# DLRM tower on one core: tile 13's layers ahead of the last gathered lots, and the last stores and loads of pairs shared by SyncE and ScalarE

## The chip, the cores and the metric

The kernel runs on 1 core of one Trainium2 chip. The metric is the time of one execution on the device in microseconds (us). All times of single instructions come from one profiled execution of the kernel before.

## The reference

For each of 2048 samples there are 128 dense features and 26 table ids. Each id picks a row of 128 values of its table. The dense row and the 26 table rows are 27 vectors of 128; all 351 inner products between two different ones of them, together with the dense features (twice), feed three layers:

```python
e = jnp.stack([tbl_0[ids[:, 0]], ..., tbl_25[ids[:, 25]]], axis=1)      # 2048 x 26 x 128
sd = jnp.einsum('bfd,bd->bf', e, dense)
ss = jnp.einsum('bfd,bgd->bfg', e, e)
pairs = ss[:, iu, ju]                                                  # iu < ju
h = jnp.concatenate([dense, sd, pairs, dense], axis=1)                 # 2048 x 607
h = jnp.maximum(h @ W_top1 + b_top1, 0.0)                              # 607 x 512
h = jnp.maximum(h @ W_top2 + b_top2, 0.0)                              # 512 x 256
y = h @ W_top3                                                         # 256 x 1
```

## The kernel before, in words

The samples are cut into 16 tiles (`TILES`) of 128, two tiles making a unit. Everything is float32. For a tile the work goes through these stages.

- **Rows of tables.** Nine tables (`CHOICE`) are held in SBUF and their rows are picked by one-hot matmuls (`select`, L543 and L545), with the one-hot parts made by VectorE (L386). The other 17 rows of each sample are gathered: GpSimd issues 17 indirect DMAs for each tile (L365), 272 in all, each 128 rows of 512 bytes into `rows`. They are grouped in five lots of 4, 4, 4, 4 and 1 (`lots`, L49).
- **Transposes.** TensorE turns each lot when its gathers have landed (`transpose_lot`, L550, matmuls at L556), and ScalarE copies it into `eT` (`copy_lot`, L468).
- **Products.** When all five lots of tile T are in `eT`, TensorE forms all inner products of the tile in four batches of 16 matmuls (`multiply`, L574), in two PSUM buffers. The copies to `gram` are ScalarE's (L497), and from tile 13 on those of batches 1 and 3 are VectorE's (L402, `SHARED_FROM`).
- **Reordering through DRAM.** SyncE stores `gram` to `gram_dram` with four DMAs (`store`, L276, DMA at L283), one for each of `QUAD` = 4 interleaved parts, in runs of 128 bytes. When all four have landed it loads the pairs back, transposed by address, with the four DMAs of `LOADS` (`bring_back`, L286, DMA at L292), of 26, 91, 117 and 117 rows of 512 bytes. Both functions issue their DMAs one after the other from SyncE's queue.
- **Layers.** Seven pieces (`PIECES`) of a tile: pieces 0 to 3 are layer 1 (2 records at L591 for the dense part, 6 at L596 for the pairs), 4 and 5 are layer 2 (8 records each at L602), 6 is layer 3 (L607). Each float32 matmul has two records. VectorE finishes each piece (L415, L418, L421). Two PSUM banks are shared in turn, so piece p waits until VectorE has done piece p - 2; pieces 4 and 6 also wait for the piece just before them.

The order is written out by hand. TensorE, ScalarE and VectorE each run the steps s = 1 to 16, with slots m = 0 to 7 in each step. In step s TensorE forms the products of tile s - 1 (batches 0 and 1 in slot 0, 2 and 3 in slot 2), turns the lots of tile s (five lots in slots 0, 2, 3, 5 and 6: `LOT_AT`), does its share of the one-hot picking, and does the pieces of layers that `PIECE_AT` (L107 to L112) lists for that slot, in this order inside a slot. The layers of tile T come in step T + 2, piece p in slot p + 1; those of tile 14 come all seven in slot 7 of step 16, and those of tile 15 after the last step (L632). So in step 15, the last with gathered lots (tile 15's), slots 1 to 7 hold one piece each of tile 13, and the last products start in slot 0 of step 16. In step 15 there is no one-hot picking left.

The end of the kernel is one chain: the last gather of tile 15 lands, its lot is turned and copied, the products of tile 15 are formed and copied, stored, loaded back as pairs, and the layers of tile 15 follow. While tile 15's pairs travel, TensorE does the layers of tile 14 and the dense matmuls of piece 0 of tile 15 (L591 stands ahead of the wait at L594).

Of the kernel before, what the change touches and what calls it, by code (L numbers as in the profile page):

```python
# [12 lines left out]
P = 128  # L13
TABLES = 26
FIELDS = TABLES + 1
COLS = FIELDS - 1
# [3 lines left out]
TILES = 16  # L20
UNITS = TILES // 2
UNIT = 2 * P
QUAD = 4
GROUPS = P // QUAD
BATCH = 8
BATCHES = GROUPS // BATCH

PAIR = 2
HALF = P // 2
# [19 lines left out]
def lots(T):  # L49

    return [list(range(f, min(f + 4, gathered(T) + 1))) for f in range(1, gathered(T) + 1, 4)]
# [22 lines left out]
L1, L2 = 4, 2  # L74
PIECES = L1 + L2 + 1
# [4 lines left out]
def cells_before(u, w):  # L80

    return min(PER_UNIT[u] * CELLS, PER_UNIT[u] * CELLS * w // WINDOW)
# [7 lines left out]
def window_of(s, m):  # L90

    return (s + 1) // 2, m + SLOTS * ((s + 1) % 2)


def lots_at(s, m):

    return [n for n, at in enumerate(LOT_AT[len(lots(s))]) if at == m] if s < TILES else []


def batches_at(m):  # L100

    return {0: (0, 1), 2: (2, 3)}.get(m, ())
# [2 lines left out]


PIECE_AT = {}  # L107
for _T in range(TILES - 2):
    for _p in range(PIECES):
        PIECE_AT.setdefault((_T + 2, _p + 1), []).append((_T, _p))  # L110
for _p in range(PIECES):
    PIECE_AT.setdefault((TILES, SLOTS - 1), []).append((TILES - 2, _p))  # L112

# [5 lines left out]
def pair_loads():  # L119

    loads, at = [], 0
    for f in range(FIELDS - 1):
        width, c, row = run_width(f), at // PC, at % PC
        assert row + width <= PC
        if loads and loads[-1][2:4] == [width, c]:
            loads[-1][1] += 1
        else:
            loads.append([f, 1, width, c, row])
        at += width
    assert at == PAIRS  # L130
    return loads


LOADS = pair_loads()
# [19 lines left out]
def dlrm_tower(nc, xT_in, ids_rows, ids_cols, tables, W_top1, b_top1, W_top2, b_top2, W_top3, out):  # L154
# [4 lines left out]
    gram_dram = nc.dram_tensor("gram_dram", [TILES, FIELDS * COLS, P], F32, kind="Internal").ap()  # L159

    with ExitStack() as ctx:
        def sb(name, shape, dt=F32):
            return ctx.enter_context(nc.sbuf_tensor(name, shape, dt))
# [4 lines left out]
        def sem(name):  # L168
            return ctx.enter_context(nc.semaphore(name))
# [11 lines left out]
        gram = sb("gram", [P, 2, PAIR, COLS, GROUPS])  # L181
        xT = sb("xT", [P, X_RING, UNIT])
        pairs = sb("pairs", [P, 2, CHUNKS, UNIT])
# [43 lines left out]
        products_out = [sem("products_out_dve"), sem("products_out_act")]  # L227
        gram_stored = [sem(f"gram_stored{i}") for i in range(2)]
        pairs_in = [sem(f"pairs_in{i}") for i in range(4)]
        layer_ready = sem("layer_ready")  # L230
# [4 lines left out]
        def copier(T, m):  # L235

            return 0 if T >= SHARED_FROM and m % 2 else 1

        def copied(who, T, m):

            last = T * BATCHES + m
            return sum(copier(n // BATCHES, n % BATCHES) == who for n in range(last + 1))

        def stored(T):

            return 16 * QUAD * (T // 2 + 1)
# [4 lines left out]
        def _(sp):  # L251
# [24 lines left out]
            def store(T):  # L276
                for who in range(2):
                    if copied(who, T, BATCHES - 1):
                        sp.wait_ge(products_out[who], copied(who, T, BATCHES - 1))
                cells = gram_dram[T].rearrange("(f g) (i q) -> i f g q", g=COLS, i=QUAD)  # L280
                for i in range(QUAD):
                    at = HALF * (i // PAIR) + FIELDS * (i % PAIR)
                    sp.dma_start(cells[i], gram[at:at + FIELDS, T % 2, i % PAIR, :, :])\  # L283
                      .then_inc(gram_stored[T % 2], 16)

            def bring_back(T):  # L286
                u = T // 2
                if T >= 4:
                    sp.wait_ge(layer_ready, PIECES * (T - 4) + L1)
                sp.wait_ge(gram_stored[T % 2], stored(T))  # L290
                for f0, fields, width, c, row in LOADS:
                    sp.dma_start(pairs[row:row + fields * width, u % 2, c, (T % 2) * P:(T % 2 + 1) * P],  # L292
                                 gram_dram[T][f0 * FIELDS:f0 * FIELDS + max(width, fields * FIELDS), :]
                                 .rearrange("(f w) s -> f w s", f=fields)[:, 0:width])\
                      .then_inc(pairs_in[T % 4], 16)
# [155 lines left out]
        @block.scalar  # L451
        def _(act):
            def upper_part(k):
                act.wait_ge(raw_in[k], 32)
                nc.scalar.copy(table_hi[0:CP, k, :, :].rearrange("p c d -> p (c d)"), raws[k % RAWS][0:CP, :])\
                  .then_inc(table_hi_ready, 1)

            def free(T):

                if T >= ET_RING:  # L460
                    act.wait_ge(products_ready, BATCHES * (T - ET_RING + 1))

            def copy_lot(T, n):
                L, f0, k = FIRST_LOT[T] + n, lots(T)[n][0], len(lots(T)[n])
                if n == 0:
                    free(T)
                act.wait_ge(lots_turned, L + 1)
                nc.scalar.copy(eT[:, T % ET_RING, :, :, f0:f0 + k].rearrange("p q i f -> p i q f"),  # L468
                               turned[L % 2][:, 0:k, :].rearrange("p f (i q) -> p i q f", i=QUAD))\
                  .then_inc(lots_out, 1)  # L470

            def copy_chosen(u, k):

                i, t = FIRST_SPREAD[u] + k, 2 * u % ET_RING
                if k == 0:
                    free(2 * u + 1)
                act.wait_ge(parts_used, TABLE_PARTS * (i + 1))
                nc.scalar.copy(eT[:, t:t + 2, :, :, FIELDS - 1 - k].rearrange("p t q i -> p t i q"),  # L478
                               chosen_ps[i % 2][:, 0:UNIT].rearrange("p (t i q) -> p t i q", t=2, i=QUAD))\
                  .then_inc(chosen_out, 1)  # L480

            def copy_dense(u):
                t = 2 * u % ET_RING
                act.wait_ge(x_in[u % X_RING], 16 * (u // X_RING + 1))
                free(2 * u + 1)
                nc.scalar.copy(eT[:, t:t + 2, :, :, 0].rearrange("p t q i -> p t i q"),  # L486
                               xT[:, u % X_RING, :].rearrange("p (t i q) -> p t i q", t=2, i=QUAD))\
                  .then_inc(dense_filled, 1)

            def copy_products(T, m):  # L490
                at = T * BATCHES + m
                if T == 0 and m == 0:
                    act.wait_ge(table_lo_ready, NS)
                if m < 2 and T >= 2:
                    act.wait_ge(gram_stored[T % 2], stored(T - 2))
                act.wait_ge(products_ready, at + 1)
                nc.scalar.copy(  # L497
                    gram[0:USED, T % 2, :, :, m * BATCH:(m + 1) * BATCH].rearrange("p i g k -> p k (i g)"),
                    product[m % 2][0:USED, 0:BATCH * PAIR * COLS].rearrange("p (k c) -> p k c", k=BATCH))\
                  .then_inc(products_out[1], 1)  # L500

            upper_part(0)
            upper_part(1)
            for k in range(PER_UNIT[0]):
                if k + 2 < NS:
                    upper_part(k + 2)
                copy_chosen(0, k)
                if k in EARLY_LOTS:
                    copy_lot(0, EARLY_LOTS[k])
            copy_dense(0)  # L510

            for s in range(1, TILES + 1):
                for m in range(SLOTS):
                    for n in batches_at(m):
                        if copier(s - 1, n) == 1:
                            copy_products(s - 1, n)
                    for n in lots_at(s, m):
                        copy_lot(s, n)
                    u, w = window_of(s, m)
                    if u < UNITS and w < WINDOW:  # L520
                        for k in range(cells_before(u, w) // CELLS, cells_before(u, w + 1) // CELLS):
                            copy_chosen(u, k)
                    if s % 2 == 1 and m == 1 and u < UNITS:
                        copy_dense(u)

        @block.tensor
        def _(pe):
# [135 lines left out]
```

## Time and profile before

| What | Value |
| --- | --- |
| median of 3 runs | 377.62 us |
| the 3 runs | 377.48, 377.62, 379.87 us |
| the profiled execution's own time | 380.66 us |
| its span in the profile | 378.9 us |
| what lies around the span | 1.76 us |
| busy in the span: PE, PEld, POOL, DVE, ACT | 339.5, 327.8, 261.5, 223.9, 152.3 us |
| mean granted TensorE clock | 0.977 |

PE is TensorE's matmuls, PEld its weight loads, DVE VectorE, ACT ScalarE, POOL GpSimd, SP SyncE; SPq is the DMA queue of SyncE. A granted clock of 1.0 is 2.4 GHz and one of 0.5 is 1.2 GHz. Idle time of an engine stands in square brackets with what ended it. The profiled execution took 3.04 us more than the median of the runs.

### The profile page before, as it was taken

To read this page: it belongs to the slowest core of one execution; us is meant where nothing else is said; L and a number is where in the kernel's file an instruction comes from. 1 tells how busy PE (TensorE), PEld (TensorE's weight loads), DVE (VectorE), ACT (ScalarE), POOL (GpSimd) and SP (SyncE) were. 2 spreads that over 40 slices of the span, in tenths; PEclk is the share of its full clock that TensorE was granted. 3 is DMA by queue.
4 is the path that set the end of the run, shared out by engine and by line. 5 is a ranking of instruction groups with operands and counts; after the bars stand their busy time and mean duration, and the time that the engine had idled before them with its cause. 6 is when DMAs were issued, how large, how long until landed. Compare 5 with 4: busy or idle time off the path is not lost.

```text
span 378.9 us, 10475 instructions
## 1 busy us (share of the span) xinstructions
PE 339.5 (90%) x4312; PEld 327.8 (87%) x4312; DVE 223.9 (59%) x705; ACT 152.3 (40%) x228; POOL 261.5 (69%) x279
## 2 busy tenths in 40 slices
PE   2776798899999999999999999999999989978856
PEld 1665698899999999999999999999998989967856
DVE  1999867455765756664756575576556476531312
ACT  2355465325353544445452625353434424331100
POOL 5777777777777777777777777777777777774000
PEclk9999999899999999999999999999999999996988
DMA  7999786455535654465545454565454542524110
GB/s 181 223 233 226 186 204 130 112 104 107 119 99 111 135 103 118 102 122 116 117 100 118 107 126 93 112 129 109 107 107 110 106 118 55 112 59 91 27 34 1
DMA packets 75924, 44.22 MB, mean 117 GB/s; under 512 B 53298, under 2 KB 69794, under 8 KB 75878
## 3 DMA queue, kind: packets, MB, share of 16 engines
q1 hardware_dynamic: 67174, 25.72, 32.3%
q0 software_dynamic: 8704, 17.84, 19.7%
q8 instruction: 34, 0.56, 0.6%
q14 instruction: 12, 0.10, 0.1%
HBM read 37.78 MB, written 5.76 MB: 115 GB/s over the span
## 4 chain that ended last, share of the span: by engine, by line
PE 57%; POOL 15%; DMA 11%; issue 6%; SPq 5%; DVE 3%; ACT 2%; POOLq 0%; ACTq 0%
POOL rows L365 15%; PE chosen_ps L543 11%; PE chosen_ps L545 11%; PE product L574 10%; PE layer_ps L596 9%; PE turned L556 7%; PE layer_ps L602 6%; PE layer_ps L591 3%; DMA gram<-in_tbl 3%; DMA rows<-in_tbl,ids 3%; DMA eT<-in_tbl 3%; SPq L283 2%; DMA gram_dram<-gram 2%; DVE onehot L386 2%; DMA pairs<-gram_dram 2%
## 5 line engine op out<-in xcount | busy, mean ns | idle before, releaser
L365 POOL DMA_INDIRECT rows<-in_tbl,ids x272 | 260.7, 958 | 84.5 <-issue 76.8
L386 DVE TENSOR_SCALAR onehot<-ids_spread,row_of 128x256 fp32r<-128x256 int32 x576 | 179.1, 378 | 15.3 <-PE chosen_ps L545 14.0
L543 PE MATMUL chosen_ps<-onehot,table_hi 125*128 125x256 f32 x576 | 153.0, 301 | 15.9 <-DVE onehot L386 15.9
L545 PE MATMUL chosen_ps<-onehot,table_lo 125*128 125x256 f32 x576 | 143.8, 285 | 0.0
L543 PEld LDWEIGHTS chosen_ps<-onehot,table_hi 125*128 125x128 f32 x576 | 110.9, 193 | 19.6 <-issue 9.9
L545 PEld LDWEIGHTS chosen_ps<-onehot,table_lo 125*128 125x128 f32 x576 | 111.2, 193 | 0.0
L468 ACT COPY eT<-turned 128x512 f32<-128x512 f32 (+1 forms) x80 | 51.4, 643 | 76.4 <-PE turned L556 74.7
L497 ACT COPY gram<-product 118x416 f32<-118x416 f32 x58 | 50.2, 913 | 60.5 <-PE product L574 58.1
L415 DVE TENSOR_SCALAR h1T<-layer_ps,b 128x128 f32<-128x128 f32 x64 | 22.5, 351 | 86.5 <-PE layer_ps L596 83.7
L478 ACT COPY eT<-chosen_ps 128x256 f32<-128x256 f32 x72 | 46.0, 638 | 43.9 <-PE chosen_ps L545 43.6
L596 PE MATMUL layer_ps<-pairs,w1p 117*128 117x128 f32 x384 | 57.2, 288 | 5.8 <-DMA pairs<-gram_dram 5.8
L574 PE MATMUL product<-eT 128*54 128x52 f32 x2048 | 58.9, 216 | 1.5 <-ACT eT L486 1.3
L574 PEld LDWEIGHTS product<-eT 128*54 128x54 f32 x2048 | 54.9, 132 | 4.0 <-issue 1.5
L596 PEld LDWEIGHTS layer_ps<-pairs,w1p 117*128 117x128 f32 x384 | 51.6, 204 | 6.2 <-DMA pairs<-gram_dram 6.2
L556 PE MATMUL turned<-ident,rows 128*128 128x128 f32 x272 | 46.3, 287 | 5.9 <-DMA rows<-in_tbl,ids 5.8
L556 PEld LDWEIGHTS turned<-ident,rows 128*128 128x128 f32 x272 | 31.4, 145 | 9.0 <-DMA rows<-in_tbl,ids 7.3
L602 PE MATMUL layer_ps<-h1T,w 128*128 128x128 f32 x256 | 33.9, 277 | 1.1 <-DVE h1T L415 1.1
L602 PEld LDWEIGHTS layer_ps<-h1T,w 128*128 128x128 f32 x256 | 31.7, 194 | 1.4 <-DVE h1T L415 1.4
L418 DVE TENSOR_SCALAR h2T<-layer_ps,b 128x128 f32<-128x128 f32 x32 | 11.2, 349 | 30.1 <-PE layer_ps L602 29.9
L591 PE MATMUL layer_ps<-xT,w1d 128*128 128x128 f32 x128 | 26.1, 287 | 0.0
L591 PEld LDWEIGHTS layer_ps<-xT,w1d 128*128 128x128 f32 x128 | 21.1, 203 | 0.1
L607 PEld LDWEIGHTS layer_ps<-w,h2T 128*128 128x128 f32 x64 | 8.4, 191 | 7.0 <-DVE h2T L418 7.0
(20 smaller groups left out, 49.5 us busy)
## 6 DMA issues: line engine op xcount, KB each, us to landing
ids_spread<-in_ids_rows SPq DMA_DIRECT2D x72, 128.0 KB
gram_dram<-gram SPq DMA_DIRECT2D x64, 87.8 KB
rows<-in_tbl,ids POOLq DMA_INDIRECT x272, 3.3
eT<-in_tbl SPq DMA_DIRECT2D x6, 448.0 KB
pairs<-gram_dram SPq DMA_DIRECT2D x32, 58.5 KB
gram<-in_tbl SPq DMA_DIRECT2D x3, 448.0 KB
xT<-in_xT SPq DMA_DIRECT2D x8, 128.0 KB, 6.2
pairs<-gram_dram SPq DMA_DIRECT2D x16, 45.5 KB
```

The source lines that it names most:

```text
L365: nc.gpsimd.indirect_dma_start(out=rows[:, at % ROWS_RING, :], out_offset=None, in_=tables[TABLE_OF[f]], in_offset=bass.IndirectOffsetOnAx ...
L386: made = nc.vector.tensor_scalar(onehot[:, at % PARTS_RING, j, :], ids_spread[:, i % IDS_RING, :], row_of[:, c:c + 1], None, ALU.is_equal)
L468: nc.scalar.copy(eT[:, T % ET_RING, :, :, f0:f0 + k].rearrange("p q i f -> p i q f"), turned[L % 2][:, 0:k, :].rearrange("p f (i q) -> p i ...
L478: nc.scalar.copy(eT[:, t:t + 2, :, :, FIELDS - 1 - k].rearrange("p t q i -> p t i q"), chosen_ps[i % 2][:, 0:UNIT].rearrange("p (t i q) -> ...
L497: nc.scalar.copy(gram[0:USED, T % 2, :, :, m * BATCH:(m + 1) * BATCH].rearrange("p i g k -> p k (i g)"), product[m % 2][0:USED, 0:BATCH * ...
L543: nc.tensor.matmul(chosen_ps[i % 2][:, 0:UNIT], table_hi[0:CP, k, c, :], hot, start=(c == 0), stop=False)
L545: last = nc.tensor.matmul(chosen_ps[i % 2][:, 0:UNIT], table_lo[0:CP, k, c, :], hot, start=False, stop=(c == CELLS - 1))
L556: last = nc.tensor.transpose(turned[L % 2][:, k, :], rows[:, (FIRST_ROW[T] + f - 1) % ROWS_RING, :], ident[:, :])
L574: last = nc.tensor.matmul(product[m % 2][half * HALF:half * HALF + PAIR * FIELDS, k * PAIR * COLS:(k + 1) * PAIR * COLS], eT[:, T % ET_RIN ...
L591: nc.tensor.matmul(bank[:, 0:P], w1d[:, p * P:(p + 1) * P], xT[:, u % X_RING, first:first + P], start=True, stop=False)
L596: last = nc.tensor.matmul(bank[:, 0:P], w1p[0:PC, c, p * P:(p + 1) * P], pairs[0:PC, u % 2, c, first:first + P], start=False, stop=(c == C ...
L602: last = nc.tensor.matmul(bank[:, 0:P], w2[:, c, (p - L1) * P:(p - L1 + 1) * P], h1T[:, c, first:first + P], start=(c == 0), stop=(c == L1 ...
```

## The change

In step 15 two pieces of tile 13's layers share each of the slots 1, 2 and 3 (pieces 0 and 1, 2 and 3, 4 and 5), and piece 6 stands in slot 4; slots 5, 6 and 7 hold none. Inside a slot the pieces still stand behind the lots. TensorE and VectorE both take their order from this table.

For tile 15 alone SyncE issues the first two of the four stores and loads 0 and 2 of `LOADS` (26 and 117 rows). ScalarE issues the other two stores and loads 1 and 3 (91 and 117 rows), at the end of its program, in `finish_products`. Each of the two waits for both engines' copies before its stores, and for all four stores before its loads.

```diff
-for _T in range(TILES - 2):
+for _T in range(TILES - 3):
     for _p in range(PIECES):
         PIECE_AT.setdefault((_T + 2, _p + 1), []).append((_T, _p))
+
+for _p, _m in enumerate([1, 1, 2, 2, 3, 3, 4]):
+    PIECE_AT.setdefault((TILES - 1, _m), []).append((TILES - 3, _p))
 for _p in range(PIECES):
     PIECE_AT.setdefault((TILES, SLOTS - 1), []).append((TILES - 2, _p))
@@ store
-                for i in range(QUAD):
+                for i in range(QUAD if T < TILES - 1 else QUAD // 2):
@@ bring_back
-                for f0, fields, width, c, row in LOADS:
+                for f0, fields, width, c, row in LOADS if T < TILES - 1 else LOADS[0::2]:
@@ scalar
+            def finish_products():
+
+                T = TILES - 1
+                act.wait_ge(products_out[0], copied(0, T, BATCHES - 1))
+                act.wait_ge(products_out[1], copied(1, T, BATCHES - 1))
+                cells = gram_dram[T].rearrange("(f g) (i q) -> i f g q", g=COLS, i=QUAD)
+                for i in range(QUAD // 2, QUAD):
+                    at = HALF * (i // PAIR) + FIELDS * (i % PAIR)
+                    act.dma_start(cells[i], gram[at:at + FIELDS, T % 2, i % PAIR, :, :])\
+                       .then_inc(gram_stored[T % 2], 16)
+                act.wait_ge(layer_ready, PIECES * (T - 4) + L1)
+                act.wait_ge(gram_stored[T % 2], stored(T))
+                for f0, fields, width, c, row in LOADS[1::2]:
+                    act.dma_start(pairs[row:row + fields * width, T // 2 % 2, c, T % 2 * P:(T % 2 + 1) * P],
+                                  gram_dram[T][f0 * FIELDS:f0 * FIELDS + max(width, fields * FIELDS), :]
+                                  .rearrange("(f w) s -> f w s", f=fields)[:, 0:width])\
+                       .then_inc(pairs_in[T % 4], 16)
...
                     if s % 2 == 1 and m == 1 and u < UNITS:
                         copy_dense(u)
+            finish_products()
```

## Rows read from the trace of the kernel before

**Rows 1.** The page: busy time by engine, and the granted clock in 40 slices.
```profile
PE 339.5 (90%) x4312; PEld 327.8 (87%) x4312; DVE 223.9 (59%) x705; ACT 152.3 (40%) x228; POOL 261.5 (69%) x279
PEclk9999999899999999999999999999999999996988
L365 POOL DMA_INDIRECT rows<-in_tbl,ids x272 | 260.7, 958 | 84.5 <-issue 76.8
```

**Rows 2.** The chain that ended last, from 320 us: start, length, what.
```profile
339.61 2.97 DMA rows<-in_tbl,ids
...
356.39 0.78 SPq L283
...
358.85 3.20 DMA gram_dram<-gram
...
362.11 0.31 SPq L292
...
364.08 2.50 DMA pairs<-gram_dram
...
366.63 1.65 PE layer_ps L596 x6
```

**Rows 3.** The timeline of TensorE around step 15: start, length, instruction, [idle before].
```profile
335.62 1.81 PE L574 MATMUL product<-eT 128*54 128x52 f32 x64
...
342.62 1.12 PE L556 MATMUL turned<-ident,rows 128*128 128x128 f32 x4 [3.71 <-DMA rows<-in_tbl,ids]
...
345.66 1.49 PE L596 MATMUL layer_ps<-pairs,w1p 117*128 117x128 f32 x6
...
347.18 0.72 PEld L556 LDWEIGHTS turned<-ident,rows 128*128 128x128 f32 x4 [0.33 <-DMA rows<-in_tbl,ids]
...
349.21 0.14 PEld L556 LDWEIGHTS turned<-ident,rows 128*128 128x128 f32 x1
...
351.02 0.58 PE L607 MATMUL layer_ps<-w,h2T 128*128 128x1 f32 x4 [0.54 <-DVE h2T L418]
...
351.52 1.81 PE L574 MATMUL product<-eT 128*54 128x52 f32 x64
```

**Rows 4.** The timeline of GpSimd: the last two gathers.
```profile
344.61 0.94 POOL L365 DMA_INDIRECT rows<-in_tbl,ids  x1 [0.30 <-issue]
345.86 0.94 POOL L365 DMA_INDIRECT rows<-in_tbl,ids  x1 [0.31 <-issue]
```

**Rows 5.** The timeline of ScalarE: the last two copies of lots.
```profile
348.34 0.67 ACT L468 COPY eT<-turned 128x512 f32<-128x512 f32 x1 [3.90 <-PE turned L556]
349.62 0.40 ACT L468 COPY eT<-turned 128x128 f32<-128x128 f32 x1 [0.62 <-PE turned L556]
```

**Rows 6.** The issue durations of the stores and the loads, of all tiles.
```profile
L283 SPq DMA_DIRECT2D gram_dram<-gram x64: 770/802/3535, 52.4 to 358.8; - x64
L292 SPq DMA_DIRECT2D pairs<-gram_dram x64: 314/740/802, 61.7 to 364.1; - x64
```

**Rows 7.** Windows in the stores of tiles 14 and 15: busy by engine, clock, DMA, GB/s.
```profile
340.50:341.20 0.70, 0.00 (x0) 0.00 (x0) 0.00 (x0) 0.00 (x0) 0.39 (x2) 1.00 0.78 121
358.00:361.00 3.00, 2.46 (x22) 2.30 (x22) 0.79 (x3) 0.00 (x0) 0.00 (x0) 1.00 0.70 107
```

**Rows 8.** Windows of two pauses of TensorE and of layer 1 at either clock.
```profile
338.90:342.62 3.72, 0.01 (x1) 0.00 (x1) 0.35 (x1) 0.00 (x0) 2.81 (x4) 0.91 0.55 105
363.21:366.63 3.42, 0.00 (x0) 0.00 (x1) 0.00 (x0) 0.00 (x0) 0.00 (x0) 0.88 0.18 50
366.63:372.66 6.03, 6.03 (x28) 6.03 (x29) 1.05 (x3) 0.00 (x0) 0.00 (x0) 0.50 0.00 0
355.37:359.20 3.83, 3.83 (x36) 3.64 (x32) 1.94 (x4) 0.15 (x1) 0.00 (x0) 1.00 0.26 42
```

**Rows 9.** An earlier fall of the clock: timeline of TensorE, and a window.
```profile
67.47 0.94 PE L596 MATMUL layer_ps<-pairs,w1p 117*128 117x128 f32 x6 [2.40 <-DMA pairs<-gram_dram]
68.34 2.80 PE L574 MATMUL product<-eT 128*54 128x52 f32 x64
```
```profile
69.00:71.00 2.00, 2.00 (x46) 1.97 (x43) 2.00 (x8) 0.90 (x1) 1.70 (x2) 0.50 0.24 66
```

## The prediction

> **What bounds the kernel now.** I read the page first. TensorE is busy for 90% of the span and GpSimd for 69%, yet GpSimd is the pacemaker: its 272 gathers take 958 ns each and most of its idle time is "issue", time in which it waits for nothing [rows 1]. At 1.25 us a gather [rows 4] 17 gathers take 21.2 us a tile, and TensorE keeps up by filling its waits with other work. Nothing in the change touches GpSimd's instructions, so the last gather starts at 345.86 as before, and only what follows can change. Next I read the chain of waits from 320 us: it runs along the gathers, then through the turned lots, the products, four stores, four loads and the layers of tile 15 [rows 2]. Third, the timeline of TensorE in step 15: it stands idle for 3.71 us before lot 2 (342.62), and then works almost without a pause, at half the clock, on lot 2, pieces 2 and 3, lot 3, pieces 4 and 5 around lot 4, and piece 6; the last products start at 351.52 [rows 3]. The reader is to see that this work is late, not the gathers: lot 4 was copied by 349.62 + 0.40 = 350.02 [rows 5], and the products start 1.50 later because pieces 5 and 6 stand ahead of them. Last, the windows of the clock: TensorE's pause of 3.42 before the last layers brings the clock down, and 28 records of layer 1 then take 6.03 us where 36 take 3.83 at 2.4 GHz [rows 8].
>
> **Part 1, the order in step 15.** No instruction is added or removed. Pieces 1, 2 and 3 move ahead of the wait for lot 2. Piece 1 delays batches 2 and 3 of tile 14 by one piece, 0.9 (3.83 us for 36 records, 8 to a piece [rows 8]), from 335.62 to 336.5 [rows 3]; this puts off tile 14's stores and loads by 0.9, which nothing on the path needs before 353. Pieces 2 and 3 are then done by about 340.6, at 2.4 GHz, inside the old idle time. Behind lot 2 stand pieces 4, 5 and 6 (two of about 1 us, VectorE's turn, and 0.58), over by 346.3; lot 3 lands at 347.15 (just before the weight load of 347.18 [rows 3]), which is 2.54 after its last gather started at 344.61 [rows 4]. So lot 4 and the products find TensorE free. Lot 4 lands, by lot 3's 2.54, at 345.86 + 2.54 = 348.40. ScalarE has lot 3's copy until 348.34 + 0.67 = 349.01 if the clock is as low as now; lot 4's copy of 0.40 ends at 349.41 [rows 5], and the products start at about 349.45. Against 351.52 that is **-2.1**. Bounds: with lot 3's copy done earlier, 348.40 plus the 0.81 from lot 4's weight load (349.21) to its copy's end (350.02), plus 0.05, is 349.26, a gain of 2.3. In the other direction lot 4's landing is seen only as "by 349.21", 3.35 after its gather started; then the gain is 1.45. The reason for such a delay would be tile 14's loads, which shift onto this gather; the gather at 339.61, with tile 14's stores under it, took 2.97 [rows 2]. I take lot 3's value, as its traffic is nearest. VectorE and ScalarE have idle time in step 15, so the changed order costs them nothing.
>
> **Part 2, the last stores.** Now four issues of about 0.82 start one after another, the last at 358.85, 2.46 after the first, and it lands 3.20 later, at 362.05 [rows 2, 6]. Two queues start the last pair at +0.82. If a store landed 3.20 after its issue as before, the gain would be 1.64. But bytes must move: 4 x 89.9 kB = 359 kB went at 107 GB/s here, with issues one by one, and the most that stores alone reached in tile 14, when they had queued up, was 121 GB/s [rows 7]. 359/107 is 3.36 us, 359/121 is 2.97: a gain of 0.4. The window in tile 14 is the nearest thing to two queues at once, so I take **-0.5**, ends 0 and 1.64. The price of an issue on ScalarE is not in the trace; I take SyncE's median of 0.80, and the ends are its 0.77 and 3.54 [rows 6].
> The Trainium skill (DMA: Bandwidth & Descriptors, "Issuing engines are not separate DMA queues") says that transfers issued by several engines interleave on the same 16 DMA engines, so that only the issuing sequencer's time is saved. By that rule the store gives the 0.4 of the measured rates; without it, 1.64.
>
> **Part 3, the last loads.** Their first issue follows the stores' landing by 0.06, and the last starts at 364.08, 2.03 after it, landing 2.50 later [rows 2]. With two queues the last load (ScalarE's second) starts after one issue of 0.78 and its gap, at +0.88. In 364 to 366 the DMA engines are mostly idle (the pause in rows 8 shows a share of 0.18), so here the issue is the price: 1.15 less, and 0.05 back for two loads that now overlap: **-1.1**, ends 0.7 and 1.2. The wait of ScalarE has nothing queued behind it; its program ends there.
>
> **Part 4, the clock.** Two effects, opposite in sign. (a) TensorE now has four pauses between 340.6 and 349.45: about 2.0 before lot 2, 0.5, 0.9, 0.8, and 0.6 before the products. The clock fell in or behind pauses of 3.72 and 3.42 [rows 8], and also behind one of only 2.40, where the products that followed took 2.80 for 64 records instead of 1.81 [rows 3, 9]. If it falls just ahead of the last products, both pairs of batches take 1.0 longer: +2.0. I give this one half: **+1.0**. (b) The pause before the last layers shrinks. TensorE ends tile 14's layers at 363.21 [rows 8] less 2.1, and the pairs arrive at 366.59 less 2.1, 0.5 and 1.1; the pause is 3.4 - 1.6 = 1.8. The low stretch now costs, by the windows: 28 records at 3.83/36 would take 3.0, and took 6.03, so 3.0 lost. A pause of 1.8 with one of 0.5 just ahead can still bring the clock down. Besides, the median run lies 3.04 under the profiled one, and a low stretch is the likeliest thing to differ between two executions of one program; so much of the 3.0 may be missing there already. I credit **-0.5**, ends 0 and -3.0.
>
> **The sum.** -2.1 - 0.5 - 1.1 + 1.0 - 0.5 = -3.2. Against the profiled execution's own 380.66 (span 378.9 and 1.76 around it) this gives 377.5; against the median of the runs, 377.62, it gives **374.4**.
>
> **The rivals.**
> - A, the stores go as fast as they are issued. For it: at 107 GB/s they were paced by an issue of 0.82. Against it: 121 GB/s at best in tile 14. Sum with 1.64: -4.3, 373.3. Chance 0.16.
> - B, the clock stays at 2.4 GHz through the last products and the last layers. For it: a pause half as long. Against it: the fall behind 2.40 in rows 9. The other terms give -3.7, the clock -1.5 to -3.0: 370.9 to 372.4, about 371.7. Chance 0.15.
> - C, the clock falls ahead of the last products and again before the last layers. For it: the many pauses of part 4. Sum: -3.7 + 2.0 = -1.7, 375.9. Chance 0.15.
> - D, the change doesn't do what it says in step 15: tile 14's later loads delay the last gather, so that lot 4 comes as late as TensorE reached it before. The term is 1.45 instead of 2.1: 375.1. Chance 0.08.
> - E, slower: ScalarE's DMA issues are dear. The place is `finish_products`. At SyncE's longest issue, 3.54, the last store starts at +3.58 instead of 2.46 (+1.1), and the last load at +3.64 instead of 2.03 (+1.6); with -2.1 and +0.5 that is +1.1, 378.7. It decides from about 3.0 us an issue. Against it: of 64 stores the median is 0.80 [rows 6]. Chance 0.04.
>
> **How the numbers follow.** The forecast has 0.42. The range holds C, D, A and most of B; outside are E and the outer parts of B: 371.4 to 377.2. A measurement of this kernel can tell about 1% from no change; 1% is 3.8 us, so "faster by over 1%" means below 373.8: B whole, three quarters of A, a fifth of the forecast's own spread, 0.35. Slower by over 1% needs E with still longer issues: 0.02. Within 1%: 0.63.
>
> **What would show it.** In the changed profile: no piece between lot 2's landing and the last products but 4, 5 and 6; the last products start 3.4 to 3.8 after the last gather's start (5.66 now); from the last copy's end to the landing of the stores 5.2 (5.7 now) with about 120 GB/s under it; from there to the first L596 of tile 15, 3.4 (4.6 now); a pause of about 1.8 ahead of it. Part 1 is wrong if lot 4 waits longer than 3.0 for its gather, part 2 if the stores' rate is well above 121 GB/s or ScalarE's issue well above 0.8, part 4 by the clock in the windows of the last products and of the last layers.

## The result, and the profile of the changed kernel

The changed kernel took 376.6 us (median of 18 runs, 374.25 to 378.88) against 378.61 us for the kernel before (18 runs, 377.13 to 380.45). The ratio is 0.9946, with a 95% interval of 0.9925 to 0.9967: 2.0 us faster, between 1.2 and 2.8. The forecast was 3.2 us and 374.4. The direction and the range held, the size of the gain did not. Of the 2.2 us between 374.4 and 376.6, 1.0 comes from the start: the three runs that the forecast started from had a median 1.0 us lower than all 18. The other 1.2 is the gain that was forecast too large.

The page of the changed kernel: the span, busy time by engine, the granted clock, and a DMA queue that the kernel before did not have (packets, MB, share).

```profile
span 376.2 us, 10477 instructions
PE 338.0 (90%) x4312; PEld 325.8 (87%) x4312; DVE 225.4 (60%) x705; ACT 152.3 (40%) x228; POOL 260.7 (69%) x279
PEclk9999999999999999999999999999999999998788
...
q10 hardware_dynamic: 1646, 0.29, 0.5%
```

The timeline of TensorE and the chain of waits show the end of the program. These lines answer to [rows 2 to 4]; L578 is the transpose, L624 layer 2, L629 layer 3, L596 the products, L618 layer 1 on the pairs. The second fence is the chain.

```profile
341.58 0.66 PE L578 MATMUL turned<-ident,rows 128*128 128x128 f32 x4 [1.70 <-DMA rows<-in_tbl,ids]
342.08 1.95 PE L624 MATMUL layer_ps<-h1T,w 128*128 128x128 f32 x16
...
344.56 0.58 PE L629 MATMUL layer_ps<-w,h2T 128*128 128x1 f32 x4 [0.54 <-DVE h2T L421]
...
346.31 1.11 PE L578 MATMUL turned<-ident,rows 128*128 128x128 f32 x4 [1.17 <-DMA rows<-in_tbl,ids]
...
347.64 0.48 PE L578 MATMUL turned<-ident,rows 128*128 128x128 f32 x1 [0.22 <-DMA rows<-in_tbl,ids]
348.60 5.39 PE L596 MATMUL product<-eT 128*54 128x52 f32 x128 [0.48 <-ACT eT L471]
```
```profile
344.99 2.61 DMA rows<-in_tbl,ids
...
348.60 5.39 PE product L596 x128
...
361.48 2.54 DMA pairs<-gram_dram
...
364.06 1.65 PE layer_ps L618 x6
```

The change does in step 15 what it says. Pieces 4, 5 and 6 are over at 345.1, before lot 3, and lot 4 is turned as soon as it lands. But the products now take 5.39 us in one stretch, as TensorE is slow in most of it. Windows of the changed kernel (length, busy time of PE, PEld, DVE, ACT and POOL, clock, DMA share, GB/s), the first in the last products, the second in the last stores, the third in the pause ahead of tile 15's layers, the fourth in those layers:

```profile
348.60:352.90 4.30, 4.30 (x92) 4.30 (x94) 0.87 (x1) 0.88 (x1) 0.00 (x0) 0.50 0.05 12
356.50:359.70 3.20, 2.66 (x24) 2.50 (x23) 0.94 (x3) 0.00 (x0) 0.00 (x0) 1.00 0.76 108
361.76:364.06 2.30, 0.00 (x0) 0.00 (x0) 0.00 (x0) 0.00 (x0) 0.00 (x0) 0.80 0.25 74
364.06:369.90 5.84, 5.84 (x27) 5.84 (x28) 1.05 (x3) 0.00 (x0) 0.00 (x0) 0.50 0.00 0
```

The clock is at 1.2 GHz in both the last products and the last layers; before, of these two only the last layers had it [rows 8], and the products took 1.81 for 64 records [rows 3]. The pause ahead of the last layers was 2.30, where the forecast had 1.8. The stores' bytes went at 108 GB/s, as before with one queue (107 [rows 7]). The issues of the two queues:

```profile
354.95 1.59 SPq L286 DMA_DIRECT2D gram_dram<-gram  x2
354.95 2.44 ACTq L513 DMA_DIRECT2D gram_dram<-gram  x2
...
360.66 1.14 SPq L295 DMA_DIRECT2D pairs<-gram_dram  x2
360.67 1.59 ACTq L518 DMA_DIRECT2D pairs<-gram_dram  x2
```

The four issues are over 2.44 after the first began, where SyncE alone took 3.28; and yet the stores land as late after the last copy as before. The whole tail, stage by stage from the start of the last gather, in the profiles of before and after (the last column is what the forecast had):

| Stage | before | after | difference | forecast |
| --- | --- | --- | --- | --- |
| last gather's start to the last products' start | 5.66 | 3.61 | -2.05 | -2.1 |
| to the end of the last copy to `gram` | 4.84 | 6.32 | +1.48 | +1.0 |
| to the loads' first issue (four stores landed) | 5.75 | 5.74 | 0.0 | -0.5 |
| to the first L596 (L618) of tile 15 | 4.52 | 3.40 | -1.12 | -1.1 |
| to the last result of VectorE | 10.34 | 10.29 | -0.05 | -0.5 |
| to the end of the span | 1.93 | 1.85 | -0.08 | 0 |
| sum | 33.04 | 31.21 | -1.83 | -3.2 |

The sum of -1.83 lies inside the interval of the runs. The rest of the difference between the spans, 0.87, is that the last gather started at 344.99 instead of 345.86. No edit explains that: in the 18 profiles of this document the last gather starts anywhere from 343.57 to 347.35, yet the first gather of tile 15 always starts 19.96 to 20.06 before it, so the scatter is there before step 15's new order begins.

One profile is not every execution. The mean granted clock of the changed kernel's 18 runs goes from 0.973 to 0.994. The seven runs at 0.985 and above took 374.25 to 375.93, the eleven at 0.982 and below 376.11 to 378.88. The profile is one of the eleven (0.982), so what it shows of the low clock is more than some executions have.

### The profile page after: what moved, and what is told of

The parts are those of the page before. It is cut to its first block, busy times and chain, and to the rows that moved or that the text cites. A ratio compares the mean times of both kernels' runs of the same rounds, so it can differ in the third digit from the quotient of the medians.

```text
span 376.2 us, 10477 instructions
## 1 busy us (share of the span) xinstructions
PE 338.0 (90%) x4312; PEld 325.8 (87%) x4312; DVE 225.4 (60%) x705; ACT 152.3 (40%) x228; POOL 260.7 (69%) x279
## 3 DMA queue, kind: packets, MB, share of 16 engines
HBM read 37.78 MB, written 5.76 MB: 116 GB/s over the span
## 4 chain that ended last, share of the span: by engine, by line
PE 61%; DMA 12%; POOL 11%; DVE 6%; issue 5%; SPq 2%; ACT 1%; POOLq 0%; DVEq 0%; ACTq 0%
PE chosen_ps L565 12%; PE chosen_ps L567 12%; POOL rows L368 11%; PE product L596 11%; PE layer_ps L618 10%; PE turned L578 7%; PE layer_ps L624 6%; DMA rows<-in_tbl,ids 5%; DMA eT<-in_tbl 4%; DVE onehot L389 4%; PE layer_ps L613 3%; DMA pairs<-gram_dram 2%; DVE table_lo L395 1%; PE layer_ps L629 1%; SPq L286 1%
## 5 line engine op out<-in xcount | busy, mean ns | idle before, releaser
L596 PE MATMUL product<-eT 128*54 128x52 f32 x2048 | 59.6, 218 | 1.8 <-ACT eT L489 1.3
L618 PE MATMUL layer_ps<-pairs,w1p 117*128 117x128 f32 x384 | 55.9, 284 | 4.3 <-DMA pairs<-gram_dram 4.3
L596 PEld LDWEIGHTS product<-eT 128*54 128x54 f32 x2048 | 55.7, 134 | 4.4 <-issue 1.4
L618 PEld LDWEIGHTS layer_ps<-pairs,w1p 117*128 117x128 f32 x384 | 50.2, 199 | 4.7 <-DMA pairs<-gram_dram 4.7
L578 PE MATMUL turned<-ident,rows 128*128 128x128 f32 x272 | 45.6, 283 | 5.8 <-DMA rows<-in_tbl,ids 5.8
L578 PEld LDWEIGHTS turned<-ident,rows 128*128 128x128 f32 x272 | 30.9, 142 | 9.3 <-DMA rows<-in_tbl,ids 7.7
L624 PE MATMUL layer_ps<-h1T,w 128*128 128x128 f32 x256 | 33.5, 276 | 1.1 <-DVE h1T L418 1.1
L624 PEld LDWEIGHTS layer_ps<-h1T,w 128*128 128x128 f32 x256 | 31.2, 192 | 1.4 <-DVE h1T L418 1.4
L629 PEld LDWEIGHTS layer_ps<-w,h2T 128*128 128x128 f32 x64 | 8.4, 191 | 7.0 <-DVE h2T L421 7.0
```

The source lines that it names most:

```text
L578: last = nc.tensor.transpose(turned[L % 2][:, k, :], rows[:, (FIRST_ROW[T] + f - 1) % ROWS_RING, :], ident[:, :])
L596: last = nc.tensor.matmul(product[m % 2][half * HALF:half * HALF + PAIR * FIELDS, k * PAIR * COLS:(k + 1) * PAIR * COLS], eT[:, T % ET_RIN ...
L618: last = nc.tensor.matmul(bank[:, 0:P], w1p[0:PC, c, p * P:(p + 1) * P], pairs[0:PC, u % 2, c, first:first + P], start=False, stop=(c == C ...
L624: last = nc.tensor.matmul(bank[:, 0:P], w2[:, c, (p - L1) * P:(p - L1 + 1) * P], h1T[:, c, first:first + P], start=(c == 0), stop=(c == L1 ...
```

## The experiments

All times below are against the kernel before, run on the same chip in between; "1.5 us faster" is the ratio taken of 378.61. In the table, the stages are those of the table above, read from each kernel's one profile; "low" marks products that ran at least in part at 1.2 GHz.

| Kernel | gather to products | products | to loads' issue | to tile 15's layers | layers |
| --- | --- | --- | --- | --- | --- |
| before | 5.66 | 4.84 | 5.75 | 4.52 | 10.34 |
| e2, e3, e4 (old order) | 5.03, 5.49, 5.13 | 4.85, 4.83, 4.82 | 5.74, 5.74, 5.76 | 3.43, 3.88, 4.43 | 10.04, 8.96, 9.53 |
| e8 (old order, wide stores) | 4.98 | 4.82 | 4.81 | 4.47 | 9.11 |
| e9 (old order, fill last) | 4.94 | 4.91 | 5.84 | 4.44 | 7.49 |
| after | 3.61 | 6.32 low | 5.74 | 3.40 | 10.29 |
| e1 (order alone) | 3.58 | 6.45 low | 5.74 | 4.48 | 9.85 |
| e7 (after, wide stores) | 3.59 | 6.25 low | 5.66 | 3.95 | 9.12 |
| e10 (one queue of wide stores) | 3.39 | 6.03 low | 4.78 | 3.91 | 10.34 |
| e13 (order, loads shared) | 3.44 | 6.16 low | 5.74 | 3.90 | 9.76 |
| e14 (after, fill last) | 3.50 | 5.93 low | 5.75 | 3.37 | 7.49 |
| e12 (after, two stores; not the whole computation) | 3.71 | 6.33 low | 3.79 | 3.38 | 7.48 |
| e5, e15 (after, fill products) | 3.36, 3.47 | 4.83, 4.83 | 5.76, 5.74 | 3.35, 3.38 | 9.11, 10.15 |
| e6, e11 (both fills) | 5.48, 5.53 | 5.26 low, 5.61 low | 5.76, 4.79 | 3.47, 3.88 | 7.48, 7.48 |
| e16 (both fills, the best) | 3.46 | 4.82 | 4.81 | 3.89 | 7.48 |

**The parts alone.** Four kernels came first, each with one part of the change. e1 has the new `PIECE_AT` and the old stores and loads:

> The changed order in step 15 alone; SyncE issues all stores and loads as before. Theory (the order brings the last products 2.0 us nearer to the last gather, and about half of it is lost because the clock falls ahead of those products in many executions): 1.0 us faster than before, last products start 3.6 after the last gather's start (5.66 before). Rival 1 (the order is worth its whole 2.0): 2.0 us faster. Rival 2 (the clock takes all of it back): no difference.

The median was 377.6, ratio 0.9961 (0.9939 to 0.9982), 1.5 us faster. The interval, 0.7 to 2.3, holds the theory and rival 1, and excludes rival 2. Its profile shows both halves of the theory: products 3.58 after the gather, and the clock low in them (6.45).

e2 has the old `PIECE_AT` and the new sharing:

> The shared stores and loads alone, order of step 15 as before. Theory (stores gain 0, loads gain 1.15): 1.1 us faster than before; from the last copy's end to the stores' landing 5.7 as before, from there to tile 15's first L596 3.4 instead of 4.6. Rival (the shorter pause of TensorE also saves clock in the last layers): 2 us or more.

376.53, ratio 0.9954 (0.9928 to 0.9981), 1.7 us faster, in an interval that holds both. The stages are the theory's, 5.74 and 3.43. The last layers took 10.04, so the shorter pause saved no clock in this profile.

e3 leaves the stores to SyncE and shares the loads. The cut is against the changed kernel; `PIECE_AT` is the old one here as well:

```diff
-                for i in range(QUAD if T < TILES - 1 else QUAD // 2):
+                for i in range(QUAD):
...
-                for i in range(QUAD // 2, QUAD):
-                    at = HALF * (i // PAIR) + FIELDS * (i % PAIR)
-                    act.dma_start(cells[i], gram[at:at + FIELDS, T % 2, i % PAIR, :, :])\
-                       .then_inc(gram_stored[T % 2], 16)
```

> Order as before, four stores by SyncE as before, only the last loads shared by SyncE and ScalarE. Theory (all of the sharing's gain is the loads'): 1.1 us faster than before, the same as with stores shared too. Rival (the stores gain at least 0.5 of it): 0.6 or less.

377.32, ratio 0.9971 (0.9942 to 1.0), 1.1 us faster, with an interval too wide for a verdict. The profile adds something that no theory had: the layers start 3.88 after the loads' first issue, not 3.4. ScalarE's first issue takes 1.34; SyncE's issues of loads have a median of 0.74 [rows 6].

```profile
361.15 1.14 SPq L292 DMA_DIRECT2D pairs<-gram_dram  x2
361.16 1.34 ACTq L508 DMA_DIRECT2D pairs<-gram_dram  x1
```

e4 shares the stores and leaves the loads to SyncE:

> Order as before, four loads by SyncE as before, only the last stores shared. Theory (the stores are bound by the DMA engines and not by the issues): within 0.3 us of before, and the four stores' bytes go at about 105 GB/s from first to last. Rival (the forecast): 0.5 faster. Other rival (issues decide): 1.6 faster.

378.5, ratio 1.0013 (0.9984 to 1.0042), and 5.76 to the loads' issue: no gain. The rival with 1.6 is excluded, and the forecast's 0.5 is about at the interval's edge (0.6); the stage in the profile decides.

**Why sharing the stores does nothing.** A store has 27 partitions. In e8 (the kernel before) and e7 (the changed kernel) every store of every tile takes 32, with five rows more that go to unused places of a padded `gram_dram`:

```diff
+WIDE = 32
-    gram_dram = nc.dram_tensor("gram_dram", [TILES, FIELDS * COLS, P], F32, kind="Internal").ap()
+    gram_dram = nc.dram_tensor("gram_dram", [TILES, WIDE * COLS, P], F32, kind="Internal").ap()
...
-                    sp.dma_start(cells[i], gram[at:at + FIELDS, T % 2, i % PAIR, :, :])\
+                    sp.dma_start(cells[i], gram[at:at + WIDE, T % 2, i % PAIR, :, :])\
...
+            nc.vector.memset(gram[:, 1, 1, 18:COLS, :], 0.0)
```

> The kernel before with the same widened stores, all issued by SyncE. Theory (with more DMA engines the issues bind: 2.46 to the last issue and about 2.6 from there to landing): 5.0 to 5.3 from the last copy's end to the loads' first issue, 0.5 below before. Rival (bytes bind): 5.7 or more, no gain.

> The changed kernel, every store widened from 27 to 32 partitions (five more rows go to unused places of a padded gram_dram). Theory (a store of 27 partitions uses only some of the DMA engines, and these bind the four stores): from the last copy's end to the loads' first issue 4.2 to 5.0 instead of 5.74, although 19% more bytes are moved; 1 us below the changed kernel. Rival (bytes or DRAM writes bind): 5.7 to 6.4.

e8 took 4.81 to the loads' issue instead of 5.75, with 19% more bytes, a little better than its theory's 5.0 to 5.3; in time it is 378.36, ratio 0.9989 (0.9965 to 1.0014), which neither shows nor excludes the 0.5 expected. e7, the same stores on two queues, took 5.66, and 377.22, ratio 0.9957 (0.9932 to 0.9982), no faster than the changed kernel. So the stage did what the theory said for one queue, and not for two. Windows in the last stores of e8 and of e7 (the last number is GB/s):

```profile
358.50:361.30 2.80, 2.26 (x21) 2.10 (x20) 0.79 (x3) 0.00 (x0) 0.00 (x0) 1.00 0.93 142
```
```profile
355.00:358.40 3.40, 2.87 (x26) 2.70 (x25) 1.01 (x3) 0.00 (x0) 0.00 (x0) 1.00 0.84 118
```

The DMA engines are busy for 0.93 of e8's stretch, against 0.70 with 27 partitions [rows 7]. One queue alone does not show what limits the narrow store, as the wide one was also issued faster (SyncE's four issues took 2.71 instead of 3.28). The two queues do: with all four narrow stores issued 0.84 sooner the rate was 108 GB/s against 107, so the issues did not limit it, and the wider shape went at 142. Nor do two queues raise the rate of the wide shape (118 against 142); why they lower it is open.

The issues of e7 show something else, which matters for the loads:

```profile
353.91 1.58 ACTq L515 DMA_DIRECT2D gram_dram<-gram  x2
359.55 2.18 ACTq L520 DMA_DIRECT2D pairs<-gram_dram  x2
```

In the changed kernel these pairs of issues took 2.44 and 1.59. So ScalarE's wide stores were not slow to issue, and its loads were, although it had just issued two stores; the layers start 3.95 after the loads' first issue, not 3.40.

e12 is the changed kernel with one store on each queue. It leaves out two of tile 15's four stores and loads tile 13's pairs in place of tile 15's:

> The changed kernel with only two of tile 15's four stores, one on each queue (the other two are left out, and the last loads read the pairs of tile 13). Theory (the transfers of the two queues go one behind the other on the same DMA engines at 0.8 each, whoever issues them): 4.0 to 4.3 from the last copy's end to the loads' first issue. Rival (two queues move their bytes side by side and only the count of issues matters): 3.3.

It took 3.79 to the loads' issue, between the two theories and nearer the first. Issued at the same moment, both had landed 3.70 after the issue, where the last of the four before took 3.20 [rows 2]: the second costs 0.5, not the 0.8 of a store queued behind another, and not nothing. How much of the 0.5 is ScalarE's own issue, 0.8 longer than SyncE's, this run does not tell. Its issues:

```profile
354.48 0.78 SPq L286 DMA_DIRECT2D gram_dram<-gram  x1
354.48 1.61 ACTq L513 DMA_DIRECT2D gram_dram<-gram  x1
...
358.24 1.14 SPq L295 DMA_DIRECT2D pairs<-gram_dram  x2
358.25 0.77 ACTq L518 DMA_DIRECT2D pairs<-gram_dram  x1
```

ScalarE's first issue, here a store, takes 1.61 and its next one 0.77. TensorE's pause ahead of tile 15's layers was only 0.34 here, and without any fill the layers took 7.48, the time at 2.4 GHz.

**What the shared stores are good for.** e13 is the changed kernel with e3's edit, so that only the loads are shared:

> The changed kernel with all four last stores back on SyncE (loads still shared). Theory (sharing the stores is worth nothing, and it only spares ScalarE's first DMA issue of 1.3 from falling on the loads): 5.7 to the loads' first issue as in the changed kernel, 3.9 from there to tile 15's first L596 instead of 3.4; 0 to 0.5 us above the changed kernel, 1.5 to 2.0 below before. Rival (the stores' sharing is worth the forecast's 0.5 in time): 1.0 below before.

377.65, ratio 0.9975 (0.9952 to 0.9998), 0.9 us faster, less than the theory's 1.5 to 2.0; in time it is the rival's number, though the interval, 0.1 to 1.8, reaches into both. But the stage that the rival names did not move: 5.74. The 0.5 lies in the next one, 3.90 against 3.40. The shared stores of 27 partitions take ScalarE's slow issue, at a place where it costs nothing; e7's stores of 32 did not take it.

**The clock.** In the next kernels TensorE transposes the identity into `chosen_ps`, which is free by then, while it would wait. The fill for the products:

```diff
+            def fill(count):
+                for _ in range(count):
+                    nc.tensor.transpose(chosen_ps[0][:, 0:P], ident[:, :], ident[:, :])
...
                     for job, p in PIECE_AT.get((s, m), []):
                         layer(job, p)
+                    if s == TILES - 1:
+                        fill({2: 8, 4: 6, 5: 2, 6: 4}.get(m, 0))
```

> The changed kernel, with 20 transposes of the identity (into a bank that is free by then) in TensorE's pauses of step 15: 8 before lot 2, 6 before lot 3, 2 before lot 4, 4 before the last products. Theory (the pauses let the clock fall ahead of the last products in many executions): the last products and their copies take 4.8 in the profile (6.3 in the changed kernel's), the median is 0.5 to 1.5 below the changed kernel's, 2.5 to 3.5 below before. Rival (the clock is not what holds the changed kernel back): within 0.3 of the changed kernel, 2.0 below before.

> The changed kernel with fills ahead of the last products only, once more, as its first 12 runs left open whether it gains. Theory (the low clock ahead of the last products costs 1.45 in most executions): 0.8 to 1.4 below the changed kernel, 2.8 to 3.4 below before. Rival (no gain in time, as in the first 12 runs): 2.0 below before, with products of 4.8 in the profile all the same.

The first time it took 377.28, ratio 0.9952 (0.9925 to 0.998), no better than the changed kernel; the second time 376.21, ratio 0.993 (0.9904 to 0.9957), 2.7 us faster than before. In both profiles the products are back at 4.83. Against the changed kernel's 0.9946 the first gained nothing and the second 0.6 us, and these runs do not settle it.

The fill ahead of tile 15's layers, `fill(12)` in front of the wait for the pairs, came with the first fill (e6), alone in the changed kernel (e14), and alone in the kernel before with 20 transposes (e9):

> The same with 12 more such transposes in the pause ahead of tile 15's layers. Theory (the pause of 2.3 still brings the clock down there, as the one of 3.4 did): from tile 15's first L596 to the last result 7.3 instead of 10.3 in the profile, the median 4.5 to 6 below before. Rival (forecast of part 4b, the pause is short enough to matter only now and then): 0.5 below the kernel with the fill before the products only.

> The changed kernel with 12 transposes of the identity in the pause ahead of tile 15's layers only. Theory (the pause of 2.3 brings the clock down in most executions, and that costs 1.5 to 3): last layers 7.5 in the profile, 1.5 us below the changed kernel, 3.5 below before. Rival (the clock in the last layers is worth little in the median, as the same fill in the kernel before gave 0.8): 2.5 to 3.0 below before.

> The kernel before with nothing changed but 20 transposes of the identity in TensorE's pause of 3.4 ahead of tile 15's layers. Theory (the low clock in the last layers costs 1.3 to 3.0 in every execution of the kernel before): from the first L596 of tile 15 to the last result 7.2 to 7.6 instead of 10.3, and 2 to 3 us faster than before. Rival (the low clock falls on those layers in few executions): under 1 us faster.

| Kernel | median | ratio | interval |
| --- | --- | --- | --- |
| e6 | 375.02 | 0.9905 | 0.9871 to 0.994 |
| e14 | 374.85 | 0.9899 | 0.9877 to 0.992 |
| e9 | 376.92 | 0.9978 | 0.9953 to 1.0003 |

The three profiles have the layers at 7.48 or 7.49, where every profile without this fill and with the whole computation has 8.96 to 10.34. e14 is 3.8 us faster than before, between 3.0 and 4.7, which is 1.8 more than the changed kernel's 2.0, as the theory had it. e6 missed in time: 3.6 us faster, where 4.5 to 6 were expected, and no better than e14, which has only one of its two fills. e9 missed as well: 0.8 us instead of 2 to 3, the interval ending at 1.8. Its fill ended 1.27 before the pairs came, so it was not short of work. The 10.34 that it was held against is the highest of the five profiles of the old order without this fill (8.96 to 10.34), which accounts for part of the miss; the rest is open. TensorE in e14, the fill (L638) and the first piece of tile 15 behind it:

```profile
360.34 1.48 PE L638 MATMUL chosen_ps<-ident 128*128 128x128 f32 x12
362.79 0.94 PE L620 MATMUL layer_ps<-pairs,w1p 117*128 117x128 f32 x6 [0.98 <-DMA pairs<-gram_dram]
```

In e6 and e11, the next one, lot 3 was turned late. In e6 GpSimd started lot 3's last gather at 343.37, and TensorE's wait ended 4.21 later, not 2.57 as in [rows 3, 4]:

```profile
343.37 0.95 POOL L368 DMA_INDIRECT rows<-in_tbl,ids  x1 [0.30 <-issue]
```
```profile
347.58 1.09 PE L578 MATMUL turned<-ident,rows 128*128 128x128 f32 x4 [2.17 <-DMA rows<-in_tbl,ids]
```

This happened in two of five profiles with the first fill and in none of the thirteen others; whether the fill causes it is open. If it does, it would explain why that fill gains so little in time: it gives back about 1.4 in the products, and now and then loses 2 ahead of them.

**A faster version.** e10 has the changed order, shared loads, four wide stores by SyncE, and one small load of the start moved to ScalarE. e11 adds both fills (9 transposes ahead of the last layers). e16 is e11 without the moved load, and with the loads shared in another way:

```diff
-                for f0, fields, width, c, row in LOADS if T < TILES - 1 else LOADS[0::2]:
+                for f0, fields, width, c, row in LOADS if T < TILES - 1 else LOADS[1:3]:
...
-                for f0, fields, width, c, row in LOADS[1::2]:
+                for f0, fields, width, c, row in LOADS[0::3]:
```

> The changed order, the last loads shared, and all four last stores by SyncE, widened to 32 partitions; ScalarE also issues one small load of the start (b2), so that the shared loads are not its first DMA. Theory (stores by one queue on more DMA engines: 4.8; loads shared by queues both used before: 3.4): 1 us below the changed kernel, 3 us below before. Rival (sharing the stores is worth something): no faster than the changed kernel.

> The same with the fills of the two pauses (20 transposes in step 15, 9 ahead of tile 15's layers). Theory: the last products 4.8 and the last layers 7.3 in the profile; 5 to 6 us below before. Rival (the clock costs nothing in most executions): as the version without the fills.

> Changed order, widened stores by SyncE, both fills, and of the last loads 26 and 117 rows (the third) by ScalarE, 91 and 117 by SyncE, so that ScalarE's slow first issue is the short one. Theory: 3.4 from the loads' first issue to tile 15's first L596 instead of 3.9; 0.4 below the version before it, 4.5 below before. Rival (ScalarE's first issue costs the same 1.3 whatever its size): 3.9, no gain.

(In e16 ScalarE has the loads of 26 rows and of the last 117; the expectation calls the latter "the third".) e10: 376.64, ratio 0.9956 (0.9929 to 0.9983), no better than the changed kernel, as its rival said, and 1.7 us faster than before where its theory had 3; in its profile 0.96 was gained at the stores and 0.5 lost at the loads. ScalarE's early load of 0.48 did not help, its next issue took 1.36 all the same. e11: 374.09, ratio 0.9892 (0.9863 to 0.9921), 4.1 us faster than before, short of the 5 to 6 expected; in its profile the late lot 3 is one place where that was lost. e16: 373.3, ratio 0.986 (0.9832 to 0.9889), 5.3 us faster than before and the lowest median here. Its gain is not the one expected: the layers still start 3.89 after the loads' issue, although ScalarE's two issues took 0.59 and 0.87 (so neither was slow, and the rival is out as well). By the chain of e16 the last load to land was SyncE's, 3.02 after it was issued, against 2.50 before [rows 2]; what held it is open. The page of e16 has the granted clock at 9 tenths or more in all 40 slices of the span, where the changed kernel's last four are at 8, 7, 8 and 8:

```profile
PEclk9999999999999999999999999999999999999999
```

## Why the prediction was too large

Three terms of the sum failed, two of them as gains that did not come and one by its size. The -0.5 for the shared stores measured 0.0, the -0.5 for a shorter stretch at the low clock in the last layers measured -0.05, and the +1.0 for the low clock in the last products measured +1.48. Together they are 1.4 us of the 1.5 by which the stages fell short of -3.2.

**What bounds the kernel** held: the last gather's start sets the end, and the stages behind it add up to a gain inside the interval of the runs. That it starts at 345.86 as before did not hold for single executions, as the scatter of 343.57 to 347.35 shows.

**Part 1 (-2.1)** held in mechanism, and in the pair of profiles in size (-2.05). That the size fits so well is in part luck: the kernel before took 5.66 in the profile I had, and 4.94 to 5.49 in the five other profiles of the old order, most of them with less of step 15 at 1.2 GHz. The mean of the six is 5.21, of the seven with the new order and no fill for the products, e12 among them (3.71), 3.55: -1.7, inside the stated ends of 1.45 and 2.3. One profile's stretch at the low clock had gone into a term that stood apart from those of the clock.

**Part 2 (-0.5) failed as a gain of the stores.** I took 121 GB/s, a peak of 0.7 us in tile 14, for the rate of two queues; the rate was 108, and the landing did not move (5.74 against 5.75; e4). The end of the range at 0 was the right one. The price of ScalarE's issue was wrong too: its first store took 1.62 and not 0.80, so the last one was issued 0.8 earlier than before and not 1.64; but as those 0.8 brought nothing either, the failed step is the rate. By the Trainium skill (DMA: Bandwidth & Descriptors, "Issuing engines are not separate DMA queues") only the issuing sequencer's time is saved; e4 agrees, with the four issues through 0.8 us earlier and nothing gained.

**Part 3 (-1.1)** held in size (-1.12), but its reason lacked a piece. With the loads alone shared it is 0.6 (3.88 to 3.91 in e3, e10 and e13), because ScalarE's first issue of a load costs 1.34 to 1.36 and not SyncE's 0.8. The changed kernel gets 1.1 because its shared stores take the slow issue first (1.61 for one in e12). The forecast counted on no slow issue at all, so that its number came out is luck.

**Part 4a (+1.0)** named the right mechanism and sized it by a chance of one half. The clock was low in the last products in all seven profiles with the new order and without the fill for the products, e12's among them, and in none of the six with the old order; it costs 1.1 to 1.6 there, 1.48 in the pair. So the fall was likelier than one half, and cheaper than 2.0. **Part 4b (-0.5)** failed: pauses of 1.85 to 2.81 brought the clock down as those of 3.35 to 3.42 did, in twelve of twelve profiles of the whole computation without a fill there; only e12's pause of 0.34 did not. It is not so in every execution: one run of e5 took 373.09 at a mean granted clock of 0.999, where e5's profiled run, whose low clock lies in part of the last layers, had 0.995. Rival C, with the clock low in both places, is what the profile shows, with 1.5 where it had 2.0; its 375.9 was the nearest of the six numbers to 376.6.

With the terms as measured the working reads -2.05 + 0.0 - 1.12 + 1.48 - 0.05 = -1.74, and -1.8 with the last row of the table. What remains open is why the order alone gave 1.5 us in time when its two stages add up to only -0.5 in the pair (-2.08 + 1.61), and -0.3 with the means (-1.66 + 1.37); its interval begins at 0.7. In the profiles the last gather also starts earlier with the new order, at 344.4 in the mean of twelve against 345.5 in the mean of the six with the old order, which would close the gap. But the difference is there already at tile 15's first gather, before the two orders part, so the new order in step 15 does not account for it, and it may be chance.

## What to carry to other kernels

Work moved out of the way of a late transfer left TensorE with small pauses here, and it then met the critical piece at half its clock: count the clock of the piece that follows, and where pauses are left ahead of it, try idle transposes (here the fill of the last pause gained 1.8 us on top of the changed kernel, and 0.8 in the kernel before). Before issues are spread over two queues, look at the bytes: here a peak of 121 GB/s over 0.7 us was no sign that a second queue would carry more than 107, and another shape of the transfer did (142). And a term that is read from one profile should be looked up for the clock it was read at, and the profile for where it lies among the runs.

## What the hardware showed that was not expected

- One of ScalarE's DMA issues in the tail is often slow: 1.34 to 1.36 (a load of 91 rows) or 1.61 to 1.62 (a store of 27 partitions), where its next ones took 0.77 to 0.81 and SyncE's 0.74 to 0.80. A small issue at the program's start (0.48) did not take that cost away (e10), nor did two stores of 32 partitions just ahead (e7); with the load of 26 rows first no issue was slow (0.59 and 0.87, e16). What makes it slow is open.
- Four stores of 32 partitions went at 142 GB/s from one queue (e8) and at 118 from two (e7); stores of 27 partitions at 107 and 108.
- In all seven profiles of the new order without fills for the products, 1.2 GHz was granted in the last products, behind pauses none of which was longer than 1.7.
